# Row scatters on two semaphores, at most two under way, in a mixture-of-experts kernel

## Chip, core and metric

One core of one Trainium2 chip. The metric is the device time of one launch in microseconds. Three launches of the kernel before took 283.83, 284.50 and 284.61 us, median 284.5.

## What is computed

The input x is 4 x 256 x 256 in float32 (1024 tokens of 256 numbers). Two steps follow, each with a tanh gate on what it adds.

```python
x = x + tanh(g_xattn) * (0.6 * sigmoid(si[:, :, None] + sj[:, None, :] + b) + 0.4 * layernorm(x))
xf = layernorm(x)                      # 1024 tokens
scores = sigmoid(xf @ w_router)        # 32 experts in 8 groups, 4 groups and then 6 experts chosen
g = einsum('th,ehm->etm', xf, gate_w); u = einsum('th,ehm->etm', xf, up_w)      # m = 176
routed = combine @ (silu(g) * u @ down_w)
shared = silu(xf @ sh_gate_w) * (xf @ sh_up_w) @ sh_down_w
x = x + tanh(g_ffn) * (routed + shared)
```

si and sj are dot products of ctx_512 with the two halves of the 1 x 128 row W. Each token goes to 6 of 32 experts, so there are 6144 pairs of token and expert.

## The kernel before

The program is written engine by engine, each with its own list of instructions, and semaphores tie the lists together. The tokens lie in J = 8 blocks of 128; JH = 4 is half of them, TOPK = 6.

**Front part.** VectorE (DVE), ScalarE (ACT) and TensorE (PE) make the first step, the layer norm, the router's scores and the choice of experts, in three portions: blocks 0-1, 2-3 and 4-7 (`PLACED`). After each portion DVE writes `row_i`, for every token six row numbers in a table `rows_dram` in HBM that is sorted by expert, and raises `s_slot`. The shared expert (`shared_gate_up`, `shared_down`) fills PE between these steps. GpSimd (POOL) also makes four small powers, `second_rstd`, for the layer norm of two blocks each; the last two stand between the first scatters.

**Scatters.** POOL's `place(j, k)` (L396 to L401) sends block j of `rows` (128 rows of 1156 bytes, 148 KB) to the rows that choice k names: one indirect DMA, 48 in all, on queue 0. In this text they are counted from 0, in the order in which they are sent. Scatters 0 to 23 (blocks 0 to 3) raise `s_scat`, 24 to 47 raise `s_rest`, 16 each. POOL sends them one behind the other and waits for none. Before the three portions it waits for `s_slot` at 1, 2 and 3. Three writes of zeros to the arrays of sums (L394) stand in queue 0 ahead of scatter 0.

**Who waits for them.** ACT and SyncE (SP) each wait for `s_tiles` (the table of tiles) and for all of `s_scat` (L528, L300), and then load tiles 0 to 3 and 4 to 7 of sorted rows with `load` (L244 to L259). `load` also waits for `s_placed` at a value that the table gives for the tile (L250), on the engine that issues it:

```python
eng.wait_ge(s_placed, (v & 3) + 1)
```

POOL raises `s_placed` to 1 when it has sent scatters 0 to 23, and to 2 when scatters 24 to 47 have landed (L427, L428). SP raises it to 3 after eight writes of zeros behind the tables of the experts (`guard`, L312), which it issues when all weights are there. The table puts first the tiles of 128 rows that the first half of the tokens fills (value 1), then those that all tokens fill (value 2), then the rest (value 3). Worked out from the inputs of the reference there are 64 tiles: 0 to 14 have value 1, 15 to 38 value 2, 39 to 63 value 3.

**Tile loop.** Per tile PE transposes the rows, multiplies with gate_w and up_w (L696), transposes the product (L704) and multiplies with down_w (L710). ACT copies the transposes (`copy_xT`, L511), makes the silu (L516), issues the loads of later tiles, and scales the result (`scale_y`, L525). The ring of loaded tiles has 8 places: ACT issues load n, for n from 9 to 31, in its turn n - 7. POOL adds each result into one of three arrays of sums in HBM with an indirect DMA (`add`, L403 to L413); the adds stand behind the scatters in its list. An add waits for the one before it on the same array, and for the result of its tile, of which 16 have a place; 4 of these places are the blocks 4 to 7 of `rows`, and ACT waits for `s_placed` at 2 before it writes them (L524).

**Weights.** SP loads the experts' weights in 24 DMAs of 704 KB on queue 1, with three under way at a time (L286, L292). Eighteen are issued before the wait for `s_scat`, six behind SP's loads of tiles 4 to 7.

Of the kernel before, what the change touches and what calls it, by code (L numbers as in the profile page):

```python
# [16 lines left out]
TOPK = 6  # L17
# [11 lines left out]
def gated_xattn_moe(nc, x, ctx, g_xattn, g_ffn, w_adj, b_adj, w_router, corr_bias, gate_w, up_w, down_w,  # L29
                    sh_gate_w, sh_up_w, sh_down_w, out):  # L30
    B, N, H = x.shape
    D = ctx.shape[2]
    E, _, M = gate_w.shape
    T = B * N
    J = T // P
# [16 lines left out]
    JH = J // 2  # L52
    REST = 16 * (J - JH) * TOPK
# [17 lines left out]
    with ExitStack() as stack:  # L71
# [6 lines left out]
        def sem(name):  # L78
            return stack.enter_context(nc.semaphore(name))
# [141 lines left out]
        s_chosen, s_pos, s_slot, s_tile_of, s_tableT, s_tiles = (sem(n) for n in  # L221
            ("s_chosen", "s_pos", "s_slot", "s_tile_of", "s_tableT", "s_tiles"))

        s_scat, s_rest, s_placed = sem("s_scat"), sem("s_rest"), sem("s_placed")
        s_shg, s_shs, s_shh, s_shy, s_shyc = (sem(n) for n in ("s_shg", "s_shs", "s_shh", "s_shy", "s_shyc"))

        s_gu, s_silu, s_h, s_hT, s_hTc, s_y, s_yc = (sem(n) for n in
# [34 lines left out]
        def _(sp):  # L262
# [34 lines left out]
                    weights(i, part)  # L297

            sp.wait_ge(s_tiles, 1)
            sp.wait_ge(s_scat, 16 * JH * TOPK)  # L300
            for t in range(XRING // 2, XRING):
                load(sp, t, t)
            for i in range(AHEAD, 8):
# [44 lines left out]
        def _(pool):  # L348
# [8 lines left out]
            def number(to, pattern, base, channel):  # L357

                n = math.prod(size for _, size in pattern)
                chain(pool.iota(iota_i[0:to.shape[0], 0:n], pattern=pattern, base=base, channel_multiplier=channel))  # L360
                chain(pool.tensor_copy(to, iota_i[0:to.shape[0], 0:n]))
# [34 lines left out]

            def place(j, k):

                done = s_scat if j < JH else s_rest
                pool.indirect_dma_start(rows_dram[:, :], bass.IndirectOffsetOnAxis(ap=row_i[:, j, k:k + 1], axis=0),  # L400
                                        rows[:, j, :], None).then_inc(done, 16)  # L401

# [12 lines left out]
            for j in range(JH):  # L415
                pool.wait_ge(s_slot, 1 + [j in js for js in PLACED].index(True))
                for k in range(TOPK):
                    place(j, k)
                    if j == 0 and k in (1, 3):
                        second_rstd(2 + k // 2)  # L420
# [3 lines left out]
            for j in range(JH, J):  # L424
                for k in range(TOPK):
                    place(j, k)
            pool.wait_ge(s_rest, REST)  # L427
            pool.sem_inc(s_placed, 1)  # L428
            for t in range(ROUND):
                add(t, t, 0)  # L430
# [7 lines left out]
        def _(act):  # L438
# [86 lines left out]
                nc.scalar.activation(y[s], pY[s % 2][:, 0:H], ACT.Copy, scale=wt[:, s:s + 1]).then_inc(s_yc, 1)  # L525

            act.wait_ge(s_tiles, 1)
            act.wait_ge(s_scat, 16 * JH * TOPK)  # L528
            for t in range(XRING // 2):
                load(act, t, t)  # L530
            copy_xT(0, 0)
# [569 lines left out]
```

## Time and profile before

| what | us |
|---|---|
| median of three launches | 284.5 |
| profiled execution, its own time | 284.85 |
| its span, first to last instruction | 283.0 |
| PE busy | 230.0 |
| POOL busy | 159.0 |
| 48 scatters, mean of one | 0.984 |
| 64 adds, mean of one | 1.55 |

The profile is of one execution. Its times count from the first instruction; the time of the execution is 1.85 us more than the span. A row of a timeline gives when an instruction began and how long its engine was busy with it. For an indirect DMA of POOL that is the time in which it is sent, not the time in which the data move; packets of the DMA queues tell the latter. Each scatter makes 48 packets in queue 0: 32 with four rows each, and 16 that raise the semaphore, one for each DMA engine.

### The profile page before, as it was taken

How to read it: one execution, taken by the hardware profiler on the slowest of the kernel's cores; microseconds unless marked ns; L12 is line 12 of the kernel's file. 1: busy time of each engine (PE TensorE's matmuls, PEld its weight loads, DVE VectorE, ACT ScalarE, POOL GpSimd, SP SyncE). 2: the span in 40 equal slices, each digit the busy share in tenths (PEclk: the TensorE clock that was granted, in tenths of full speed). 3: DMA queues.
4: the chain of work that ended last, by engine and by line, in shares of the span. 5: the costliest groups of instructions: out<-in, count | busy, mean ns of one | idle time of the engine just before them, and what ended most of it. 6: DMA issues, size and time to landing. Idle time of an engine off the chain costs nothing.

```text
span 283.0 us, 5136 instructions
## 1 busy us (share of the span) xinstructions
PE 230.0 (81%) x1055; PEld 178.8 (63%) x1056; DVE 125.8 (44%) x521; ACT 86.0 (30%) x237; POOL 159.0 (56%) x146
## 2 busy tenths in 40 slices
PE   7959996895571079999999999999999999999100
PEld 6857775673350047777777777777777777777000
DVE  3378983833911013334433444443444343445324
ACT  3134420010000023443434444344444344443100
POOL 6035576673777713557645766655566656566510
PEclk9995999798775579999999999999999999999855
DMA  5899998999996429999997777776766757644787
GB/s 148 246 242 231 405 379 307 241 306 309 263 365 189 145 90 232 292 284 221 233 252 135 127 147 121 113 108 104 118 113 116 109 104 122 91 52 53 190 212 265
DMA packets 43246, 55.07 MB, mean 195 GB/s; under 512 B 5656, under 2 KB 37752, under 8 KB 43224
## 3 DMA queue, kind: packets, MB, share of 16 engines
q1 hardware_dynamic: 26168, 31.64, 38.8%
q0 software_dynamic: 12432, 19.04, 35.0%
q10 hardware_dynamic: 4624, 4.15, 5.5%
q8 instruction: 8, 0.13, 0.2%
q14 instruction: 14, 0.11, 0.1%
HBM read 32.36 MB, written 22.45 MB: 194 GB/s over the span
## 4 chain that ended last, share of the span: by engine, by line
PE 67%; issue 8%; DMA 8%; ACTq 6%; DVE 5%; another core or an unknown queue 2%; ACT 2%; SPq 1%; POOLq 0%; DVEq 0%
PE pG L696 26%; PE pY L710 18%; PE pG L634 7%; PE pX L690 5%; PE pH L704 5%; PE pY L645 4%; DMA sum_dram<-rows,idx 3%; DMA badj<-in_L_xattn_b_dram 3%; ACTq L259 2%; ACTq L246 2%; DMA wgu<-sum_dram 2%; PE pH L600 1%; ACTq L250 1%; DVE xs L1071 1%
## 5 line engine op out<-in xcount | busy, mean ns | idle before, releaser
L696 PE MATMUL pG<-wgu,sdown 128*128 x256 | 88.1, 467 | 13.0 <-issue 13.0
L412 POOL DMA_INDIRECT sum_dram<-xnT,idx x32 | 49.6, 1550 | 39.1 <-ACT xnT L525 23.3
L710 PE MATMUL pY<-wd,sup 88*128 x256 | 65.8, 379 | 0.0
L696 PEld LDWEIGHTS pG<-wgu,sdown 128*128 128x128 f32 x256 | 44.5, 194 | 27.8 <-issue 14.3
L400 POOL DMA_INDIRECT rows_dram<-rows,row_i x48 | 47.2, 984 | 25.1 <-issue 13.5
L1027 DVE COPY sup<-pH 88x256 f32<-88x256 f32 x64 | 26.9, 421 | 68.1 <-PE pH L704 64.7
L710 PEld LDWEIGHTS pY<-wd,sup 88*128 88x128 f32 x256 | 43.5, 190 | 3.7 <-issue 0.2
L412 POOL DMA_INDIRECT sum_dram<-rows,idx x16 | 25.0, 1560 | 17.7 <-ACT rows L525 9.7
L511 ACT ACTIVATE sdown<-pX 128x256 f32<-128x256 f32 x64 | 24.0, 376 | 27.2 <-issue 26.4
L516 ACT ACTIVATE sgate<-pG 128x176 f32<-128x176 f32 x64 | 20.3, 317 | 35.1 <-PE pG L696 29.7
L704 PEld LDWEIGHTS pH<-ident,sgate 128*88 128x88 f32 x128 | 20.2, 161 | 16.9 <-DVE sgate L1023 1.6
L1023 DVE TENSOR_TENSOR sgate<-sgate,pG 128x176 f32<-128x176 f32 x64 | 20.7, 324 | 18.1 <-ACT sgate L516 17.9
L704 PE MATMUL pH<-ident,sgate 128*88 128x128 f32 x128 | 24.7, 275 | 0.7 <-DVE sgate L1023 0.7
L525 ACT ACTIVATE xnT<-pY,wt 128x256 f32<-128x256 f32 x32 | 15.1, 473 | 30.9 <-issue 13.8
L645 PE MATMUL pY<-sdown,wgu 128*128 128x256 f32 (+1 forms) x48 | 16.7, 503 | 6.7 <-DVE wgu L925 3.5
L645 PEld LDWEIGHTS pY<-sdown,wgu 128*128 128x128 f32 (+1 forms) x48 | 12.0, 256 | 10.6 <-issue 4.4
L690 PEld LDWEIGHTS pX<-ident,xg 128*128 128x128 f32 x64 | 12.3, 197 | 5.6 <-issue 4.3
L690 PE MATMUL pX<-ident,xg 128*128 128x128 f32 x64 | 13.1, 287 | 3.1 <-issue 3.1
L634 PE MATMUL pG<-xnT,sgate 128*128 128x256 f32 (+1 forms) x48 | 14.7, 435 | 0.3 <-issue 0.3
L484 ACT ACTIVATE wgu<-pG 128x256 f32<-128x256 f32 (+1 forms) x12 | 4.5, 382 | 31.1 <-PE pG L634 21.6
L690 PEld LDWEIGHTS pX<-ident,rows 128*128 128x128 f32 x64 | 12.5, 195 | 1.5
L634 PE MATMUL pG<-xnT,sup 128*128 128x256 f32 (+1 forms) x48 | 13.3, 402 | 0.0
(166 smaller groups left out, 243.9 us busy)
## 6 DMA issues: line engine op xcount, KB each, us to landing
wd<-in_L_ffn_down_w_dram SPq DMA_DIRECT2D x8, 704.0 KB
wgu<-in_L_ffn_gate_w_dram SPq DMA_DIRECT2D x8, 704.0 KB, 11.3
wgu<-in_L_ffn_up_w_dram SPq DMA_DIRECT2D x8, 704.0 KB, 13.2
sum_dram<-zeros POOLq DMA_DIRECT2D x3, 1152.0 KB
wgu<-sum_dram SPq DMA_DIRECT2D x12, 256.0 KB, 4.3
rows<-rows_dram SPq DMA_DIRECT2D x20, 144.5 KB
xg<-rows_dram ACTq DMA_DIRECT2D x16, 144.5 KB
rows_dram<-zeros SPq DMA_DIRECT2D x8, 289.0 KB, 5.1
```

The source lines that it names most:

```text
L400: pool.indirect_dma_start(rows_dram[:, :], bass.IndirectOffsetOnAxis(ap=row_i[:, j, k:k + 1], axis=0), rows[:, j, :], None).then_inc(done, 16)
L412: pool.indirect_dma_start(sums_dram[INTO[s]][:, :], bass.IndirectOffsetOnAxis(ap=idx[:, s:s + 1], axis=0), y[s], None, compute_op=ALU.add) ...
L511: nc.scalar.activation(xT[:, par, :, :].rearrange("p k t -> p (k t)"), pX[par][:, 0:K * P], ACT.Copy).then_inc(s_xTc, 1)
L516: nc.scalar.activation(sg[:, par, :], pG[par][:, 0:M], ACT.Silu).then_inc(s_silu, 1)
L634: ins = nc.tensor.matmul(pG[u % 2][0:m, i * GROUP * P:(i + 1) * GROUP * P], w[:, k, c], xnT[:, k, b * GROUP * P:(b + 1) * GROUP * P], star ...
L645: ins = nc.tensor.matmul(pY[j % 2][:, 0:H], sh[0:m, b % 2, i, (j % GROUP) * P:(j % GROUP + 1) * P], sdown[0:m, i, :], start=(i == 0), stop ...
L690: ins = nc.tensor.transpose(pX[par][:, k * P:(k + 1) * P], xg[s][:, 0:H].rearrange("t (p k) -> t k p", k=K)[:, k, :], ident[:, :])
L696: ins = nc.tensor.matmul(pG[par][:, 0:2 * M].rearrange("t (g m) -> t g m", g=2), xT[:, par, k, :], wgu[:, bass.ds(e, 1), :, k, :].rearrang ...
L704: ins = nc.tensor.transpose(pH[par][0:MI, i * P:(i + 1) * P], h[:, par, :].rearrange("t (p i) -> t i p", i=I)[:, i, :], ident[:, :])
L710: ins = nc.tensor.matmul(pY[par][:, 0:H], hT[0:MI, par, i, :], wd[:, bass.ds(e, 1), i, :], start=(i == 0), stop=(i == I - 1))
L1023: V.tensor_tensor(h[:, par, :], sg[:, par, :], pG[par][:, M:2 * M], ALU.mult).then_inc(s_h, 1)
L1027: V.tensor_copy(hT[0:MI, par, :, :].rearrange("p i t -> p (i t)"), pH[par][0:MI, 0:I * P]).then_inc(s_hTc, 1)
```

## The change

The scatters of each half take two semaphores in turn. From the third scatter of each half on, POOL waits before it sends one until the scatter two before it has landed. Those who waited for all scatters of a half now wait for both semaphores, at half the count.

```diff
-        s_scat, s_rest, s_placed = sem("s_scat"), sem("s_rest"), sem("s_placed")
+        s_scat, s_rest = ([sem(f"{n}{i}") for i in range(2)] for n in ("s_scat", "s_rest"))
+        s_placed = sem("s_placed")
...
-            sp.wait_ge(s_scat, 16 * JH * TOPK)
+            for scat in s_scat:
+                sp.wait_ge(scat, 16 * JH * TOPK // 2)
...
             def place(j, k):
 
-                done = s_scat if j < JH else s_rest
+                sent = (j % JH) * TOPK + k
+                done = (s_scat if j < JH else s_rest)[sent % 2]
+                if sent >= 2:
+                    pool.wait_ge(done, 16 * (sent // 2))
                 pool.indirect_dma_start(rows_dram[:, :], bass.IndirectOffsetOnAxis(ap=row_i[:, j, k:k + 1], axis=0),
                                         rows[:, j, :], None).then_inc(done, 16)
...
-            pool.wait_ge(s_rest, REST)
+            for rest in s_rest:
+                pool.wait_ge(rest, REST // 2)
             pool.sem_inc(s_placed, 1)
...
-            act.wait_ge(s_scat, 16 * JH * TOPK)
+            for scat in s_scat:
+                act.wait_ge(scat, 16 * JH * TOPK // 2)
```

No instruction changes its place; waits are added. On POOL, from the writes of zeros on, with the semaphores that each instruction waits for, before:

```order
L394 DMA sum_dram<-zeros 128x9x256 x3
L400 DMA rows_dram<-rows,row_i 34944x289 [waits s_slot]
L400 DMA rows_dram<-rows,row_i 34944x289
L389 TENSOR_TENSOR rstd<-rstd,power 128x2 [waits s_var]
L400 DMA rows_dram<-rows,row_i 34944x289 x2
L389 TENSOR_TENSOR rstd<-rstd,power 128x2 [waits s_var]
L400 DMA rows_dram<-rows,row_i 34944x289 x2
```

and with the change:

```order
L396 DMA sum_dram<-zeros 128x9x256 x3
L405 DMA rows_dram<-rows,row_i 34944x289 [waits s_slot]
L405 DMA rows_dram<-rows,row_i 34944x289
L391 TENSOR_TENSOR rstd<-rstd,power 128x2 [waits s_var]
L405 DMA rows_dram<-rows,row_i 34944x289 [waits s_scat0]
L405 DMA rows_dram<-rows,row_i 34944x289 [waits s_scat1]
L391 TENSOR_TENSOR rstd<-rstd,power 128x2 [waits s_var]
L405 DMA rows_dram<-rows,row_i 34944x289 [waits s_scat0]
L405 DMA rows_dram<-rows,row_i 34944x289 [waits s_scat1]
```

The second power after the scatters began now stands behind two waits for landings.

## Rows read from the trace of the kernel before

**Rows 1.** Page, slices of 7.07 us: granted TensorE clock, and busy share of the DMA engines.

```profile
PEclk9995999798775579999999999999999999999855
DMA  5899998999996429999997777776766757644787
```


**Rows 2.** Timeline, PE: start, length, line, operation, tiles, idle before it and releaser.

```profile
99.58 2.71 PE L696 MATMUL pG<-wgu,sdown 128*128 x4 [12.71 <-issue]
...
105.56 1.45 PE L696 MATMUL pG<-wgu,sdown 128*128 x4 [0.25 <-issue]
...
108.15 1.35 PE L696 MATMUL pG<-wgu,sdown 128*128 x4
```


**Rows 3.** Timeline, ACT.

```profile
98.95 0.66 ACT L511 ACTIVATE sdown<-pX 128x256 f32<-128x256 f32 x2 [25.77 <-issue]
...
125.51 0.34 ACTq L259 DMA_DIRECT2D rows<-rows_dram  x1
```


**Rows 4.** Chain of waits on ACT's queue: start, length, what.

```profile
79.38 0.35 ACTq L246
...
91.20 0.70 ACTq L246
...
101.70 0.70 ACTq L259
```


**Rows 5.** Timeline, POOL, scatters and one power.

```profile
30.91 1.07 POOL L400 DMA_INDIRECT rows_dram<-rows,row_i  x1 [4.66 <-DVE row_i L919]
...
36.98 0.72 POOL L389 TENSOR_TENSOR rstd<-rstd,power 128x2 f32<-128x2 f32 x1 [0.30 <-DVE rstd L839]
...
50.65 1.09 POOL L400 DMA_INDIRECT rows_dram<-rows,row_i  x1 [2.68 <-DVE row_i L919]
...
64.78 0.97 POOL L400 DMA_INDIRECT rows_dram<-rows,row_i  x1 [0.30 <-issue]
70.01 0.97 POOL L400 DMA_INDIRECT rows_dram<-rows,row_i  x1 [4.26 <-DVE row_i L919]
...
99.41 0.96 POOL L400 DMA_INDIRECT rows_dram<-rows,row_i  x1 [0.30 <-issue]
```


**Rows 6.** DMA queues (packets, MB, share): 36.3 to 41.4, 52.7 to 57.0, 70.9 to 75.7, 99.41 to 101.5 us.

```profile
q0 software_dynamic: 327, 1.18, 58.5%
...
q1 hardware_dynamic: 536, 0.86, 101.2%
q0 software_dynamic: 30, 0.09, 7.3%
...
q0 software_dynamic: 39, 0.13, 8.6%
...
q0 software_dynamic: 96, 0.30, 35.9%
```


**Rows 7.** Timeline, POOL, adds.

```profile
109.39 1.61 POOL L412 DMA_INDIRECT sum_dram<-xnT,idx  x1 [9.01 <-ACT xnT L525]
...
118.19 1.55 POOL L412 DMA_INDIRECT sum_dram<-xnT,idx  x1 [1.93 <-DMA sum_dram<-xnT,idx]
...
153.19 1.55 POOL L412 DMA_INDIRECT sum_dram<-xnT,idx  x1 [2.16 <-DMA sum_dram<-rows,idx]
...
158.75 1.55 POOL L412 DMA_INDIRECT sum_dram<-xnT,idx  x1 [0.30 <-DMA sum_dram<-xnT,idx]
```


**Rows 8.** DMA queues in 41 to 86 and in 53 to 57 us.

```profile
q1 hardware_dynamic: 5435, 8.14, 62.4%
...
q1 hardware_dynamic: 482, 0.77, 99.4%
```


**Rows 9.** Timeline, SP.

```profile
104.56 0.43 SPq L286 DMA_DIRECT2D wd<-in_L_ffn_down_w_dram  x1
...
118.60 0.37 SPq L292 DMA_DIRECT2D wgu<-in_L_ffn_up_w_dram  x1
130.60 16.35 SPq L312 DMA_DIRECT2D rows_dram<-zeros  x8
```


## The prediction

> **What bounds the kernel now.** I read the slices of the page first. PE has its full clock and is busy in all slices from the 16th on, while between 85 and 106 us it stands nearly idle, its clock falls to half and the DMA engines get idle too [rows 1]. The timeline of PE shows the gap: the first gate-and-up product of the tile loop (gate-up 0 below) begins at 99.58 after 12.7 us idle, gate-up 2 at 105.56, and from there a tile takes about 2.5 us [rows 2]. All tiles follow in a row, so whatever moves the start of this loop, or stops it once, moves the end by the same.
>
> What holds the start? ACT copies the first transposes at 98.95 only [rows 3], because its queue first issues four loads. The chain of waits shows each step of these loads: at 79.38 us reading a table entry takes 0.35 us, at 91.20 it takes 0.70, and at 101.70 issuing one DMA does too [rows 4]. Three loads took 23.0 us there (79.38 to 102.40), 7.7 each; with steps as long as at 79.38 I estimate 1.4 us for one. The slowness ends about when POOL's scatters do: the last one is sent at 99.41 [rows 5]. I call this the **slow steps**. They would fit a serial resource that needs 1.40 us a scatter while POOL sends one every 1.28 us (24 in 70.01 to 100.4): it falls behind by one scatter after about ten, and is done at 70.01 + 24 x 1.40 = 103.6, near 102.4. That is a fit to this row, not a cause that the trace shows.
>
> **How long a scatter is under way.** Nothing in the trace waits for scatters two by two, so I bound it by packets. Low end: in 99.41 to 101.5 us queue 0 moved 96 packets, the 48 of scatter 46 and the 48 of 47 [rows 6], so 47, sent at 99.41, landed 2.1 us later, with no other traffic. High end: scatter 12 was sent at 50.65 into an empty queue beside the weights; by 57.0 only 30 packets had moved, so it took over 6.3 us. Scatter 24 (70.01) had moved 39 packets by 75.7, over 5.7 us [rows 5, 6]. The adds say the same: the add at 118.19, beside the weights, waited for one sent at 109.39, some 8.7 us; the add at 158.75, without them, followed one of 153.19 after at most 5.5 us [rows 7]. With two under way POOL sends one per half of this time: **1.05 us (so no wait at all, POOL's own 1.28 us counts) to about 3.5 us**. I take 5.5 us, or one every 2.75 us, beside the weights: nearer to scatters 12 and 24, since a queue that holds two is mostly empty.
>
> **Skill and trace.** The row shows over 6.3 us beside the weights. The Trainium skill, DMA: Bandwidth & Descriptors, section Anatomy of one DMA, gives about 2.0 us plus the bytes by 436 GB/s; for 148 KB that is an estimate of 2.34 us. The undisturbed landing of 2.1 us agrees with it, the two beside the weights don't. By that page the wait never binds, and the time stays (second rival).
>
> **The change, step by step.**
> 1. *Scatters 0 to 23.* Scatters 0 and 1 stand behind the zeros; queue 0 moved 1.18 MB in 36.3 to 41.4 [rows 6], the rest of the zeros and the first two scatters; I place the landing of scatter 0 at 41.3. So scatter 2 goes at 41.4 instead of 34.26. The last power (36.98 now [rows 5]) follows scatter 3, at about 44; DVE's norm of blocks 6 and 7 and the choice for blocks 2 and 3 come 7 us later. That is covered: scatters 12 on need this choice at about 53, and POOL gets there at about 66.
> 2. *Weights.* In 41 to 86 us queue 1 moved 8.14 MB, beside scatters; nearly alone it moved 0.77 MB in 4 us, 193 KB/us [rows 8]. With fewer scatters beside it, some 205 KB/us, the 18 DMAs are in at 80. Until then (80 - 41.4) / 2.75 = 14 more scatters go, 16 in all. The other 8 of the half follow at 1.28 us each: 23 goes at 90 (now 64.78), lands at 92.3. The table of tiles is there long before (ACT reads it at 79.38 now [rows 4]), so `s_scat` is the last wait of ACT and SP, where today it is not.
> 3. *Start of the loop.* Wide spacing leaves no slow steps: ACT's four loads take 5.7 us, gate-up 0 begins 0.6 us later as now (98.95 to 99.58), at 98.8 instead of 99.58, gate-up 2 about 2 us earlier than 105.56. **Worth -1 to -2 us**, and swallowed by step 5.
> 4. *Scatters 24 to 47.* Four have gone by 98.5, during ACT's and SP's loads (28 sent in all). Then SP issues the six held weight DMAs, 4.3 MB, some 20 us (now 104.56 to beyond 118.60 [rows 9]): 7 scatters. Then eight writes of zeros, now 130.60 and 17 us long [rows 9], at 1.8 us a scatter (two under way for 3.6 us, between the bounds): 10. Three more at 1.3. So 47 goes at about 140 instead of 99.41 and lands at 142.5, and `s_placed` gets 2 then instead of at 102.
> 5. *Who waits.* Tile 15 is the first with value 2. ACT issues its load in its turn 8, at 125.51 today [rows 3], two us earlier with step 3. Now it waits there until 142.5, with the scaling of tile 7 and all later copies and silus behind it. PE runs on for a tile or so: about 2 us. So the loop loses 142.5 - 125.5 - 2 = **15 us**.
> 6. *The adds* start at 142.5 instead of 109.39 [rows 7]. Their cover is the 16 places of results: add 0 is needed at turn 17, some 20 us after the stop, and an add takes 1.86 us to send against 2.5 us a tile, so they catch up. Without this cover each missing us would add to the end. The two extra wait instructions cost tenths of a us: nothing.
>
> Sum: the profiled execution took 284.85, and 284.85 + 15 = 299.9; the median of before is 0.35 lower, so I forecast **299.5 us**, slower by 15.
>
> **Rivals.**
> - *Faster: less slow steps, and the waits bind little.* If two scatters beside the weights land in 3.3 us (scatters that follow closely in a filled queue do pass in about 1 us each), one goes every 1.65 us. Then 23 lands at 81, gate-up 0 begins at 87 instead of 99.58, ACT reaches the load of tile 15 at 112 or 113, and 47 lands at 118, less than the 127.5 from which the loop loses: 284.85 - 9.5 = about **275.5 us**. Against it speak scatters 12 and 24 [rows 6]. It decides below one scatter every 1.9 us. Chance 0.2.
> - *The wait never binds.* The order is as before and the slow steps stay: **284.5**. For it speaks the 2.1 us landing, which the trace shows where the queue is quiet, against it that two of the three portions go beside weights. Chance 0.07.
> - *Slow steps come back at the loads.* From 80 us on scatters go every 1.28 us again; after nine, at 91.5, the steps would slow down, and ACT's four loads, at 7.7 us each, last until 47 is sent, near 121. Gate-up 0 begins at 120, 20.5 later than 99.58: 284.5 + 20.5 = **305**. For it: the steps occur at 91 and 101 us, when the 18 weight DMAs are in. Against: the loads themselves delay scatters, which spreads them. Chance 0.13.
> - *The forecast's case*, 0.6.
>
> **Range.** One scatter every 2.0 us beside the weights gives about 287, every 3.5 us gives 309 (scatter 47 lands at 151). The faster rival at one every 1.75 us gives 279. Range 279 to 309; half of the faster rival lies below, a little of the slower cases above. A measurement of this kernel can tell about 0.3% from no change. Faster 0.2, same 0.07, slower 0.73.
>
> **What would show it.** Right: on POOL's timeline, pairs of scatters some 5 us apart from 41 us on, released by the DMAs of scatters; the last near 140; no table reads of 0.70 us on ACT's queue; a stop of PE near 125 to 140 that ends with the last scatter; adds at 1.86 us apart behind it. Wrong: scatters every 1.3 to 1.9 us beside the weights, the first gate-up before 90 (the faster rival), or steps of 0.70 us at ACT's loads (the slower). If PE passes tile 15 before the last scatter landed, my reading of the table is wrong.

## The result, and the profile after

| what | before | after |
|---|---|---|
| median of 10 launches, us | 284.55 (283.56 to 287.0) | 314.99 (310.41 to 316.83) |
| profiled execution, us | 284.85 | 310.66 |
| its span, us | 283.0 | 308.6 |

The changed kernel is slower: ratio 1.101, 95% interval 1.095 to 1.106. The ratio is not the quotient of the two medians in the table, because it leaves out the launches that lie over 1.5% above the fastest of their kernel, four of the changed kernel's. Of its launches, the one with the trace lies at the low end; the trace explains 25.8 us (310.66 - 284.85), and no trace shows the other 4.6.

The slices of the page (7.7 us each) answer to [rows 1]. From slice 8 to the last two, PE's clock is now half in two places, slices 12 to 14 and 19 to 20, where before it was half in one, slices 13 and 14. DMA falls to 2 or 3 tenths in slices 11 to 13.

```profile
PEclk9757985999755599985589999999999999999955
DMA  5989998999223999874377867877777666644778
```

The groups of the page name both waits: 66.9 us of POOL's idle time end with the landing of a scatter, and PE waits 19.8 us ahead of its gate-ups for ACT.

```profile
L703 PE MATMUL pG<-wgu,sdown 128*128 x256 | 89.3, 472 | 19.8 <-ACT sdown L517 19.8
L405 POOL DMA_INDIRECT rows_dram<-rows,row_i x48 | 46.8, 976 | 74.7 <-DMA rows_dram<-rows,row_i 66.9
```

POOL's timeline, against [rows 5, 7] (start, length, line, operation, idle before it and releaser):

```profile
42.32 1.03 POOL L405 DMA_INDIRECT rows_dram<-rows,row_i  x1 [8.89 <-DMA rows_dram<-rows,row_i]
...
44.65 0.73 POOL L391 TENSOR_TENSOR rstd<-rstd,power 128x2 f32<-128x2 f32 x1
...
77.78 0.97 POOL L405 DMA_INDIRECT rows_dram<-rows,row_i  x1 [1.71 <-DMA rows_dram<-rows,row_i]
...
94.44 0.97 POOL L405 DMA_INDIRECT rows_dram<-rows,row_i  x1 [0.55 <-DMA rows_dram<-rows,row_i]
95.71 0.97 POOL L405 DMA_INDIRECT rows_dram<-rows,row_i  x1 [0.30 <-issue]
...
147.75 0.97 POOL L405 DMA_INDIRECT rows_dram<-rows,row_i  x1 [0.32 <-DMA rows_dram<-rows,row_i]
151.10 1.61 POOL L417 DMA_INDIRECT sum_dram<-xnT,idx  x1 [2.38 <-DMA rows_dram<-rows,row_i]
153.02 1.59 POOL L417 DMA_INDIRECT sum_dram<-xnT,idx  x1 [0.30 <-ACT scores L531]
```

Scatter 2 goes at 42.32 and not at 34, the last power runs at 44.65, scatter 12 goes at 77.78, 23 at 94.44 and 47 at 147.75 (before: 99.41). The first add follows at 151.10, the next one 1.92 us later.

The chain of waits that ends last runs through the scatters from 30 to 150 us. These are some of its longest pieces; each goes from the sending of one scatter to what lets POOL send another (start, length, what):

```profile
42.32 7.23 DMA rows_dram<-rows,row_i
49.83 7.77 DMA rows_dram<-rows,row_i
...
67.28 7.55 DMA rows_dram<-rows,row_i
...
83.56 2.79 DMA rows_dram<-rows,row_i
```

Beside the weights one such piece, in which two scatters are sent, takes 7.2 to 7.8 us. Undisturbed, between 79.33 and 98.41, it takes 2.5 to 2.8, mostly with 0.27 us of issue behind it.

SP's timeline, against [rows 9]: the last of the 18 first weight DMAs, the first of the six held ones (the last went at 118.53), the zeros.

```profile
70.33 0.37 SPq L293 DMA_DIRECT2D wgu<-in_L_ffn_up_w_dram  x1
...
103.35 0.43 SPq L287 DMA_DIRECT2D wd<-in_L_ffn_down_w_dram  x1
...
129.09 12.05 SPq L314 DMA_DIRECT2D rows_dram<-zeros  x8
```

ACT's timeline, against [rows 3]: its four loads, and the load of tile 15.

```profile
98.47 4.80 ACTq L260 DMA_DIRECT2D xg<-rows_dram  x4
...
150.56 0.34 ACTq L260 DMA_DIRECT2D rows<-rows_dram  x1
151.01 0.47 ACT L531 ACTIVATE xnT<-pY,wt 128x256 f32<-128x256 f32 x1 [21.59 <-SPq L325]
```

PE's timeline, against [rows 2]: the transposes of tiles 0 and 1, gate-ups 0 and 2, then 10, 11 with the product behind it, and 12.

```profile
101.38 0.67 PE L697 MATMUL pX<-ident,xg 128*128 128x128 f32 x2 [25.01 <-DMA xg<-rows_dram]
104.05 0.70 PE L697 MATMUL pX<-ident,xg 128*128 128x128 f32 x2 [2.00 <-DMA xg<-rows_dram]
105.45 2.71 PE L703 MATMUL pG<-wgu,sdown 128*128 x4 [0.69 <-ACT sdown L517]
...
110.25 1.35 PE L703 MATMUL pG<-wgu,sdown 128*128 x4
...
130.22 1.35 PE L703 MATMUL pG<-wgu,sdown 128*128 x4
...
152.00 2.71 PE L703 MATMUL pG<-wgu,sdown 128*128 x4 [19.13 <-ACT sdown L517]
...
154.93 1.86 PE L717 MATMUL pY<-wd,sup 88*128 x4
...
156.86 1.35 PE L703 MATMUL pG<-wgu,sdown 128*128 x4
```

The profile names SP's line 325 for ACT's 21.59 us; that is inferred. What ended was the wait ahead of the load at 150.56, which goes 2.8 us after scatter 47 was sent. PE stops behind gate-up 10 for 19 us, while ACT waits at the load of tile 15, and goes on at half clock: 2.71 us instead of 1.35 for gate-up 11, 1.86 instead of 1.03 for the product behind it (the granted clock is 0.50 in 152.00 to 154.70 us, and 1.00 from 156.86 on).

### The profile page after: what moved, and what is told of

Same layout as the page of the kernel before. It is cut to its first block, busy times and chain, and to the rows that moved or that the text cites. A ratio compares the mean times of both kernels' runs of the same rounds, so it can differ in the third digit from the quotient of the medians.

```text
span 308.6 us, 5139 instructions
## 1 busy us (share of the span) xinstructions
PE 225.1 (73%) x1055; PEld 175.6 (57%) x1056; DVE 125.7 (41%) x521; ACT 86.7 (28%) x237; POOL 159.0 (52%) x146
## 4 chain that ended last, share of the span: by engine, by line
PE 42%; DMA 41%; DVE 6%; issue 5%; POOL 2%; ACT 1%; ACTq 1%; SPq 1%; POOLq 0%; DVEq 0%
DMA rows_dram<-rows,row_i 35%; PE pG L703 20%; PE pY L717 15%; PE pX L697 4%; PE pH L711 4%; DMA sum_dram<-rows,idx 3%; DMA badj<-in_L_xattn_b_dram 3%; POOL rows_dram L405 2%; DMA wgu<-sum_dram 2%; DVE xs L1078 1%; DVE rows L828 1%; SPq L341 1%; DVE stats L841 0%; DVE stats L789 0%; DVE xs L834 0%
## 5 line engine op out<-in xcount | busy, mean ns | idle before, releaser
L703 PE MATMUL pG<-wgu,sdown 128*128 x256 | 89.3, 472 | 19.8 <-ACT sdown L517 19.8
L405 POOL DMA_INDIRECT rows_dram<-rows,row_i x48 | 46.8, 976 | 74.7 <-DMA rows_dram<-rows,row_i 66.9
L717 PE MATMUL pY<-wd,sup 88*128 x256 | 66.6, 383 | 0.0
L703 PEld LDWEIGHTS pG<-wgu,sdown 128*128 128x128 f32 x256 | 45.2, 197 | 34.6 <-issue 21.6
L1040 DVE COPY wt<-xg 128x1 f32 x32 | 4.9, 154 | 35.2 <-DMA xg<-rows_dram 24.5
L641 PE MATMUL pG<-xnT,sgate 128*128 128x256 f32 (+1 forms) x48 | 15.6, 455 | 0.3 <-issue 0.3
L641 PE MATMUL pG<-xnT,sup 128*128 128x256 f32 (+1 forms) x48 | 14.1, 422 | 0.0
L697 PE MATMUL pX<-ident,rows 128*128 128x128 f32 x64 | 12.4, 275 | 0.0
L652 PE MATMUL pY<-sdown,wgu 128*128 128x256 f32 (+1 forms) x48 | 11.1, 381 | 0.6 <-DVE wgu L932 0.6
```

The lines of the kernel that those rows point to most:

```text
L641: ins = nc.tensor.matmul(pG[u % 2][0:m, i * GROUP * P:(i + 1) * GROUP * P], w[:, k, c], xnT[:, k, b * GROUP * P:(b + 1) * GROUP * P], star ...
L697: ins = nc.tensor.transpose(pX[par][:, k * P:(k + 1) * P], xg[s][:, 0:H].rearrange("t (p k) -> t k p", k=K)[:, k, :], ident[:, :])
L703: ins = nc.tensor.matmul(pG[par][:, 0:2 * M].rearrange("t (g m) -> t g m", g=2), xT[:, par, k, :], wgu[:, bass.ds(e, 1), :, k, :].rearrang ...
L717: ins = nc.tensor.matmul(pY[par][:, 0:H], hT[0:MI, par, i, :], wd[:, bass.ds(e, 1), i, :], start=(i == 0), stop=(i == I - 1))
```

## Experiments

Each is compared with the kernel before, run beside it on the same chip (284.5 to 287.6 us).

### Two semaphores without the limit

The changed kernel without these two lines:

```diff
-                if sent >= 2:
-                    pool.wait_ge(done, 16 * (sent // 2))
```

> Theory A (only the wait for landings costs): two semaphores in turn without any limit change nothing, 284.5 us within 1 us; scatters 24 to 47 again one per 1.28 us, the last sent near 99.4, slow steps on ACT's queue again until about 102. Rival (sixteen increments per scatter on one semaphore are what slows the other engines' queues): the slow steps vanish, the first gate-up begins near 86 instead of 99.6, time near 272 us.

Measured: 284.79 us, ratio 1.001 (0.998 to 1.005). Gate-up 0 begins at 100.52, so the slow steps are there as before. The second semaphore costs nothing that shows; all of the loss is the limit.

### The limit on one half of the scatters

```diff
-                if sent >= 2:
+                if sent >= 2 and j < JH:
```

> Theory A (the stop of 20 us at tile 15 comes from the late landing of scatter 47, the late start from that of scatter 23): scatter 23 goes near 94.5 as in the changed kernel and the first gate-up begins near 105.5, 6 us later than before, but scatters 24 to 47 go one per 1.28 us and the last lands near 128, before ACT reaches the load of tile 15 (near 130): no stop, about 290 us. If the slow steps come back after ten scatters without a pause (from about 107 us on), they slow the tile loop itself until about 129: up to 300 us. Rival (the limit costs the same per scatter in either half): about half of the 26 us, 298 us, with a stop at tile 15.

Measured: 308.77 us in two launches, ratio 1.085 (1.077 to 1.092), more than either theory gave. PE's timeline, gate-ups 0, 3 and 4:

```profile
105.83 2.71 PE L703 MATMUL pG<-wgu,sdown 128*128 x4 [0.50 <-ACT sdown L517]
...
118.46 2.71 PE L703 MATMUL pG<-wgu,sdown 128*128 x4 [3.33 <-issue]
...
133.06 2.55 PE L703 MATMUL pG<-wgu,sdown 128*128 x4
```

and ACT's, its four loads and the silu of tile 2:

```profile
98.65 4.66 ACTq L260 DMA_DIRECT2D xg<-rows_dram  x4
...
127.64 0.32 ACT L522 ACTIVATE sgate<-pG 128x176 f32<-128x176 f32 x1 [9.42 <-remote]
```

The loads are quick again (4.66 us for four). But scatters 24 to 47 now follow every 1.28 us until 125.25, and the slow steps come back *inside the tile loop*: gate-up 4 begins 14.6 us after gate-up 3, and ACT gets the signal for that silu after 9.42 us of idle time. I had looked for them at ACT's loads alone. They end when the scatters do.

With the limit on the second half (`j >= JH`):

> Theory A: up to 70 us as before; scatters 24 to 47 then go 3.3 us apart beside weights, so no slow steps at ACT's loads: first gate-up near 85 instead of 99.6. But scatter 47 lands only near 130 to 135, and ACT, at the load of tile 15 from 111 on, stops for some 20 us: 288 to 293 us in all. Rival (the slow steps have nothing to do with the spacing of scatters): first gate-up at 99 again, stop of 5 to 8 us: 290 to 293 us; the first gate-up tells the two apart.

Measured: 291.39 us in two launches, ratio 1.024 (1.017 to 1.030), as expected. PE's gate-ups 0, 10 and 11:

```profile
86.74 2.71 PE L703 MATMUL pG<-wgu,sdown 128*128 x4 [0.48 <-ACT sdown L517]
...
112.24 1.35 PE L703 MATMUL pG<-wgu,sdown 128*128 x4
...
132.97 2.71 PE L703 MATMUL pG<-wgu,sdown 128*128 x4 [18.07 <-ACT sdown L517]
```

Gate-up 0 at 86.74: without the 1.28 us spacing the slow steps at the start are gone, which gives 13 us. Then the wait for `s_placed` at 2 takes 20.7 us from the loop (112.24 to 132.97) where a tile needs 2.5. So **the limit has both effects, a gain and a larger loss**, and the wait behind it is one for scatter 47.

### Three and four under way

The same code with three or four semaphores in turn and counts by 3 or 4.

> Three semaphores in turn, at most three scatters under way. Theory A (a scatter beside weights is under way for some 6.3 us, so one goes per 2.1 us there instead of 3.2 to 3.6): scatter 23 lands near 85, first gate-up near 91, scatter 47 lands near 129 and ACT stops at the load of tile 15 (from 117 on) for some 10 us: 284 to 289 us. Rival (two more under way fill the queue and each takes longer in proportion): one per 3 us, 300 us or more.

Measured: 291.63 and 302.68 us, too few and too far apart for a ratio, and both above what Theory A gave. The trace is of the launch of 302.68 us: scatters 24 to 47 went 1.28 us apart until 118.35, and gate-ups 2 and 3 began at 109.77 and 120.22.

> Four semaphores in turn. Theory A: one scatter per 1.6 us beside weights, so they are spaced widely enough that the slow steps don't come, and yet scatter 47 lands near 113, about when ACT reaches the load of tile 15: 270 to 277 us, faster than before. Without weights beside them nothing spaces the scatters, so slow steps may come between 77 and 100 us. Rival (slow steps come from the number of scatters under way): with four under way they are as in the kernel before, 284 us or more.

Measured: 292.01 us, ratio 1.022 (1.014 to 1.029), 15 us or more above what I expected. PE's gate-ups 0, 2 and 3:

```profile
101.04 2.71 PE L703 MATMUL pG<-wgu,sdown 128*128 x4 [8.54 <-issue]
...
106.61 1.35 PE L703 MATMUL pG<-wgu,sdown 128*128 x4
...
116.17 2.71 PE L703 MATMUL pG<-wgu,sdown 128*128 x4 [3.98 <-ACT sdown L517]
```

From 80.36 to 112.25 POOL never waited for a landing and sent every 1.28 us.

Beside the weights the three limits can be compared: two under way gave one scatter every 3.5 us (42.32 to 77.78 in the changed kernel, 10 sent), three one every 2.6 (43.17 to 77.07, 13 sent), four one every 2.0 (44.91 to 76.53, 16 sent). The number under way times the spacing is 7 to 8 us each time. So, worked out from the spacing, a scatter there was under way for some 7 to 8 us however many went with it; both expectations took 6.3, and this speaks against the rival of the first, that each takes longer in proportion; the launch of 302.68 us lies where that rival put it, but with 1.28 us between scatters 24 to 47.

A limit of three or four doesn't bind once the weights are in, so it loses time beside the weights and keeps the slow steps. It is the wrong tool: **what must be held down is the rate where scatters are quick, and a limit on those under way holds it down most where they are slow.**

### The rate alone

No wait for landings; fillers on POOL behind each of scatters 24 to 47 set the spacing.

```diff
                                         rows[:, j, :], None).then_inc(done, 16)
+                for _ in range(2 if j >= JH else 0):
+                    chain(pool.memset(half_f[:, :], 0.0))
```

`half_f` is a buffer of one column that nothing else uses, and `chain` makes POOL wait for the filler's own end.

> Two tiny memsets, each waited for, stand behind each of the scatters 24 to 47; one semaphore per half as before, no wait for a landing. Theory A (slow steps come when scatters follow closer than about 1.4 us for ten in a row): scatters some 1.5 to 1.6 us apart, no slow steps after 80 us, first gate-up near 86 instead of 99.6, last scatter lands near 109, before ACT reaches the load of tile 15 near 112: 271 to 274 us. Rival (slow steps come from the number of scatters under way or from the DMA traffic, not from their spacing): slow steps as before, until the last scatter near 107, and 290 us or more.

Measured: **270.74 us, ratio 0.950 (0.946 to 0.955)**, faster than the kernel before by 13.8 us, and than the changed one by far more. POOL's timeline:

```profile
69.04 0.97 POOL L400 DMA_INDIRECT rows_dram<-rows,row_i  x1 [4.24 <-DVE row_i L921]
70.00 0.28 POOL L403 MEMSET half_f<- 128x1 f32 x2
70.56 0.97 POOL L400 DMA_INDIRECT rows_dram<-rows,row_i  x1 [0.28 <-POOL half_f L403]
```

ACT's chain of waits in its first loads, with PE's first gate-up:

```profile
79.33 0.09 ACTq L259
...
79.51 4.89 DMA xg<-rows_dram
...
85.91 2.71 PE pG L698 x4
```

In the kernel before, the same chain has steps of 0.70 us from here on [rows 4]:

```profile
80.58 0.70 ACTq L259
```

With the fillers there is no such step; the loads of tiles 0 to 3 are issued in 4.82 us, the first one lands and PE starts at 85.91 instead of 99.58.

With one filler, behind all scatters:

> One waited-for memset behind each of the 48 scatters, no wait for a landing: one scatter per about 1.40 us. This is the bound that the fit of 1.40 us per scatter gives. Theory A: slow steps just vanish or shrink to their last piece in all three portions, first gate-up between 80 and 86: 265 to 272 us. Rival (two memsets worked by something other than spacing, or the bound is nearer to 1.5): slow steps remain through most of the third portion, first gate-up beyond 92, 278 us or more.

Measured: 285.09 us, ratio 0.999 (0.995 to 1.003), and not the 265 to 272 expected. Scatters 24 to 47 went 1.36 us apart; gate-up 0 began at 91.00, gate-up 3 only at 106.55. With two behind all:

> Two memsets behind each of the 48 scatters, one scatter per 1.52 us in all portions. Theory A: the slow steps at 45 to 49 and 61 to 67 us vanish too; the second portion starts near 49 and ends near 67, the third starts there instead of at 69, the table of tiles is there near 71, first gate-up near 80 against 85.9 with pacing in the third portion alone: 264 to 268 us. Rival (the early slow steps are hidden behind the scatters' own time): 270 to 271 us as with the third portion alone.

Measured: 271.16 us, ratio 0.950 (0.945 to 0.956), as the rival said. Scatter 23 went at 67.92 and the tables of tiles were read early, but the loads then ran beside the last weights, and PE waited for the first one:

```profile
82.81 0.67 PE L692 MATMUL pX<-ident,xg 128*128 128x128 f32 x2 [12.97 <-DMA xg<-rows_dram]
...
85.28 2.71 PE L698 MATMUL pG<-wgu,sdown 128*128 x4 [0.61 <-ACT sdown L513]
```

This run shows one thing more: signals come late also *beside the weights*. VectorE's timeline has the same instruction in the kernel before and, as the second row, with two fillers behind all scatters:

```profile
49.36 0.23 DVE L913 TENSOR_TENSOR mark<-pH,region 128x64 f32<-128x64 f32 x1 [4.58 <-remote]
...
44.39 0.23 DVE L915 TENSOR_TENSOR mark<-pH,region 128x64 f32<-128x64 f32 x1 [0.26 <-PE pH L617]
```

Before, VectorE idled 4.58 us while scatters 0 to 11 went, 1.28 us apart (the last at 47.00), and 7.48 us until 67.85 with scatters 12 to 23; with 1.52 us between them it idled 0.26 and 1.95 us. The time that this freed was worth nothing here (271.16 against 270.74 us).

One, one longer, and three fillers behind scatters 24 to 47 only:

> The kernel before, with one filler instruction on POOL behind each of scatters 24 to 47, so that these go every 1.36 us instead of every 1.28; scatters 0 to 23 as before, no wait for landings. If the slow steps come from a resource that needs about 1.40 us a scatter, it falls behind by only 1 us in 24 scatters: ACT's four loads take about 5 us, gate-up 0 begins at 86 to 90, 270 to 276 us. If they come whenever some ten to fifteen scatters follow in a row at less than about 1.4 us, as in the run with one filler behind all scatters (gate-ups 96.7, 106.6, 110.5): slow steps from about 88 us on until scatter 47 at 101, first gate-ups at 86, 89, then one or two of 5 to 10 us, 276 to 284 us.

> The kernel before, with one longer filler on POOL (the matrix of ones below the diagonal, 128x128 bf16, which nobody reads any more, is overwritten) behind each of scatters 24 to 47: one scatter every 1.45 us, between the 1.36 that kept the slow steps and the 1.52 that ended them. If there is a fixed spacing below which the slow steps come, the changed kernel's undisturbed 1.47 us, which showed none, puts it below 1.47: no slow steps or one or two, 270 to 276 us. If the slow steps need a gap as long as that of two fillers, they come as with 1.36: 280 to 286 us.

> The kernel before, with three filler instructions on POOL behind each of scatters 24 to 47: one every 1.68 us. No slow steps. The last scatter goes at about 108, before ACT needs tile 15 at about 112: 270 to 272 us, the same as with two fillers (1.52 us). If even 1.52 us still cost something (steps of PE that are hidden in its waits), this run is faster than 270 us.

| spacing of scatters 24 to 47, us | gate-up 0 | time, us | ratio (95%) |
|---|---|---|---|
| 1.28 (before) | 99.58 | 284.5 | |
| 1.36 | 94.56 | 285.56 | 0.998 (0.994 to 1.002) |
| 1.48 | 86.84 | 274.30 | 0.959 (0.948 to 0.970) |
| 1.52 | 85.91 | 270.74 | 0.950 (0.946 to 0.955) |
| 1.67 | 85.47 | 270.68 | 0.948 (0.943 to 0.952) |

The run at 1.36 contradicts the fit of the prediction. ACT's chain of waits shows steps of 0.70 us from 79.49 on, with scatter 24 sent at 69.27 and seven more behind it, and no later than before:

```profile
78.29 0.35 ACTq L259
...
79.49 0.71 ACTq L259
```

A resource that needs 1.40 us would lag by 0.3 us after seven scatters. With 1.48 no such step shows in the chain, but two tiles took 3.6 and 3.8 us instead of 2.5, in this row of PE's gate-ups:

```profile
97.72 1.35 PE L698 MATMUL pG<-wgu,sdown 128*128 x4
...
101.36 1.45 PE L698 MATMUL pG<-wgu,sdown 128*128 x4 [0.66 <-issue]
...
105.12 1.45 PE L698 MATMUL pG<-wgu,sdown 128*128 x4 [0.62 <-issue]
```

But the run with 1.52 behind all scatters has two such tiles as well (97.84, 101.65, 105.43), and the one with 1.52 behind the last 24 has none, so the spacing alone doesn't set them. Where such tiles occur ACT and VectorE idle for up to 3.1 us with the mark `remote`, as in the slow steps, so a weaker form of the late signals can't be ruled out. The steps of 0.70 us end between 1.36 and 1.48 us; **what it is that falls behind stays open**.

### The held weights behind the scatters

In the changed kernel, SP waits for `s_placed` at 2 before it issues the six held weight DMAs and the writes of zeros behind them.

```diff
+            sp.wait_ge(s_placed, 2)
             for i in range(AHEAD, 8):
```

> The changed kernel, and SP waits until scatters 24 to 47 have landed before it issues the six held weight DMAs and the writes of zeros. If the lateness of scatter 47 (147.75 us in the changed kernel) comes from what runs beside the scatters: scatters 24 to 47 go every 1.5 us, as 14 of them did between 77.8 and 98.7, so the last is sent at about 131 and lands at 133, ACT issues the load of tile 15 at about 133 or 134 instead of 150.6. The weights then arrive late, from 133 on, so the loop may stop again at the first tile of the last experts; the time is between 300 and 315. If the wait for two landings alone made scatters late, whatever is beside them: the last is again sent at about 147, and the time is 325 or more.

Measured: 315.43 us, ratio 1.107 (1.100 to 1.114). Scatter 24 went at 95.93 and 47 at 134.46, so 38.5 us for what takes 52.0 in the changed kernel (95.71 to 147.75). The expected 131 was missed by 3.5; the loads of tiles, still beside the scatters, are a likely reason. At 1.28 us each the 23 steps from scatter 24 to 47 would take 29.4 us, so 13.5 of the 22.6 us of lateness in the second half are the traffic of weights and zeros, which the limit turns into a wait. This run doesn't tell the weights from the zeros. The time itself says nothing of this, because the loop now stops for the late weights: the chain of waits puts 11.32 us before gate-up 9 down to a DMA of `up_w`, sent at 138.33. PE's gate-ups 8 and 9:

```profile
127.19 1.35 PE L704 MATMUL pG<-wgu,sdown 128*128 x4
...
149.82 2.71 PE L704 MATMUL pG<-wgu,sdown 128*128 x4 [19.97 <-SPq L268]
```

## Why the prediction was wrong

The direction, the place of the stop and its releaser were right; the loss was forecast as 15 us and came out as 25.8 in the profiled execution and 30 in the medians, outside the range. What failed is the size of three terms: the rate of the scatters (steps 2 and 4), which put the landing of scatter 47 at 149.8 instead of 142.5; the slack in front of the stop and the signal after the landing (step 5), 1.6 us together; and PE's half clock after the stop, 2.4 us, which the sum left out. The terms:

- **Step 1** held: 42.32 against 41.4, the last power at 44.65 against 44, both covered.
- **Step 2, one scatter every 2.75 us beside the weights, was too quick.** From 42.32 to 77.78 POOL sent ten, one every 3.5 us. By 77.78 us, when the weights were about in (forecast 80), 12 had gone; at the forecast's rate it would have been 15 by then (16 by 80). The rows said "over 6.3" and "over 5.7" us [rows 5, 6]; I took 5.5, below both, because a queue that holds two is mostly empty. Being emptier did not make a scatter quicker. Nor was the queue of scatter 12 empty, as the prediction had it: 33 packets of earlier scatters still moved between 50.65 and 52.7 us. In the kernel before several scatters stood in the queue, and by the count of packets scatters 12 to 23 all landed between 52.7 and 70.9, one every 1.5 us beside the weights; two under way gave less than half of that rate. Here the trace and the estimate from the Trainium skill, DMA: Bandwidth & Descriptors, section Anatomy of one DMA (2.34 us), stay far apart, while the undisturbed landing, 2.1 us after the sending, agrees with it.
- **Step 2, 1.28 us a scatter undisturbed, was too quick as well.** I compared half of 2.1 us with POOL's own 1.28 and saw no wait. But between the landing of a scatter, 2.1 us after its sending, and the next one that waits for it pass some 0.8 us more: a pair takes some 2.97 us, one every 1.49 (14 between 77.78 and 98.67). Both together put scatter 23 at 94.44 instead of 90: 4.4 us.
- **Step 3.** No slow steps, as forecast, and four loads in 4.8 us. Gate-up 0 came at 105.45 and not at 98.8: 4.4 us from step 2, the rest because ACT reads the table only when `s_scat` is there (its first load goes at 98.47, 2 us after scatter 23 had landed) and PE then waits for the first two loaded tiles (101.38 and 104.05), which stood in no term. Step 5 swallows it, as the prediction said of this step.
- **Step 4.** From scatter 23 to 47 it took 53.3 us and not 50. The six held weight DMAs were given 20 us; SP issued its first zeros 25.7 us after the first of them (103.35 to 129.09), and the rows of the kernel before had already shown 26.0 (104.56 to 130.60) [rows 9]. Scatters 28 to 36 went 3.3 us apart beside them; beside the zeros, 36 to 43 went 1.86 us apart, as good as the forecast's 1.8. 47 landed near 149.8 instead of 142.5: 7.3 us, with the 4.4 of step 2 in it.
- **Step 5.** Tile 15 was the place, and ACT's load of it went at 150.56 instead of 125.51. Gate-up 11, by the timeline at 128.12 before, began at 152.00: 23.9 us, which is the 15 forecast, 7.3 for the late landing and a rest of 1.6, for less slack than 2 us and for the signal from the landing to ACT. **The half clock after the stop was left out**: gate-up 12 is 26.2 us late (156.86, before 130.61), 2.4 us more. The profile before showed this too, at gate-up 0 [rows 2]. Some 0.5 us came back later: 25.8.
- **Step 6** held: adds 1.9 us apart from 151.10 on, nothing at the end.
- The other 4.6 us lie between the profiled execution and the median. The forecast took one launch as good for all; the changed kernel's launches lie 6 us apart, before's 3.4. Here the time hangs on how 48 scatters get through beside weights, so a spread is plausible, but this was not traced.

Of the rivals, the faster one's second part was real: spacing out the scatters takes the slow steps away and is worth 13 to 14 us. It fell because its condition (one scatter under 1.9 us beside the weights) was missed by nearly a factor of two (3.5). The slow steps that come back did so in three experiments, where POOL sent at 1.28 us in the quiet, and not in the changed kernel itself, whose quiet rate is 1.49. The forecast's range went wrong at its upper end: 3.5 us a scatter, which is what came, was taken as the worst, with the undisturbed rate, the signal and the clock kept at one value each. It gave 309 us for a landing at 151; the landing came at 149.8, and even the low launch of the trace took 310.66.

## To carry to other kernels

A limit on transfers under way costs most where other traffic is heaviest (with two, 3.5 us a scatter), and little where the queue is quiet (1.49 instead of 1.28 us with two, nothing with three or four); if the trouble is the rate, set the rate, with a filler or with useful work between the sends (here 270.7 us against 284.5, and 315 with the limit). When a trace says "over 6.3 us", the forecast must not lie below it, and the range must reach well above. A wait for landings runs at the landing time plus the time from there to the next send (0.8 us here), not at the landing time alone; and a stop of PE costs its length and then a tile at half clock (2.4 us here).

## What the runs showed of the hardware

- POOL's indirect DMAs of 128 rows, sent every 1.28 or 1.36 us, slow down other engines: after eight or more in a row each step of ACT's sequencer takes 0.70 us instead of 0.02 to 0.35, and signals reach ACT and DVE after idle gaps of up to 9.8 us (three under way) and 9.9 us (one filler behind all), until the last of them is sent or shortly after. The late signals come in the quiet and beside the weights (VectorE at 49.36 and 67.85 us, before). Among scatters spaced by 1.48, 1.52 or 1.67 us the steps of 0.70 us never showed, but at 1.48, and in one of two runs at 1.52, engines still idled up to 3.1 us for a signal. It does not hang on the semaphores (two in turn: same time), nor on a deep queue: with the limit of four it came as before.
- Beside the weights a scatter of 148 KB took 7.2 to 7.8 us until POOL could go on, against 2.5 to 2.8 undisturbed, where its last packet moved 2.1 us after the sending. By the spacing with two, three and four under way (3.5, 2.6 and 2.0 us) it was under way for 7 to 8 us in each case.

The runs tell these effects apart from one another; what causes them in the chip they do not show.
